# Gated cross-attention block: starting an item's exponentials at 24 of its 32 maxima

## What was changed

The turns of an item begin when 24 of its maxima are known; the last eight are taken in the first four turns of its own step, two a turn, and the other 12 turns take the first 24 maxima of the next item. The second half's maximum is computed, transposed in turn 5, split and moved within the item's own step, before turn 8, which reads it. Some projections move by one turn. In the last step the four-bank ("deep") scheme for scores begins at turn 7 instead of turn 1.

```diff
-MAXIMA_OF = (2, 1, 3, 3, 3, 3, 3, 0, 0, 2, 3, 3, 3, 3, 0, 0)
-SPREAD = ((0, 0, 0, 0), (0, 0, 0, 1), (0, 1, 0, 1), (0, 1, 1, 1))
+EARLY = 24
+LATE = A_TURNS - EARLY
...
-            def maxima_of_first_heads(n, first):
-                maxima(n, first, HALF)
-                new_maximum(n, 0)
+            def maxima_from(i, first, last):
+                if first < LATE:
+                    maxima(i, EARLY + first, EARLY + min(last, LATE))
+                if last > LATE:
+                    maxima(i + 1, max(first, LATE) - LATE, last - LATE)
...
                 normalise(m)
-                maxima(n, 0, 3)
+                maxima_from(i, 0, 3)
                 merge(f, 1 - p)
-                maxima(n, 3, 12)
+                maxima_from(i, 3, 8)
+                new_maximum(i, 1)
+                maxima_from(i, 8, 9)
                 q_rest(m)
-                maxima(n, 12, 15)
+                maxima_from(i, 9, 11)
+                minus_maximum(i, 1)
+                maxima_from(i, 11, 13)
                 k_rest(m, 0)
-                maxima_of_first_heads(n, 15)
-                maxima(n, 16, 18)
+                maxima_from(i, 13, 16)
                 k_rest(m, 1)
                 residual(f, 1 - p)
-                maxima(n, 18, 20)
+                maxima_from(i, 16, 24)
+                new_maximum(n, 0)
+                round_hidden(f, 0)
+                maxima_from(i, 24, 28)
                 minus_maximum(n, 0)
-                maxima(n, 20, 26)
-                round_hidden(f, 0)
-                maxima(n, 26, 32)
-                new_maximum(n, 1)
                 round_hidden(f, 1)
-                minus_maximum(n, 1)
+                maxima_from(i, 28, 32)
                 output(f)
...
-            maxima(0, 24, 32)
+            maxima(0, 21, EARLY)
+
+            normalise(2)
+            maxima_from(0, 0, 8)
             new_maximum(0, 1)
+            maxima_from(0, 8, 9)
+            q_rest(2)
+            maxima_from(0, 9, 11)
             minus_maximum(0, 1)
...
             f, last = 2 * rounds, 2 * rounds + 1
+            maxima(last, EARLY, EARLY + 3)
             merge(f, 0)
+            maxima(last, EARLY + 3, A_TURNS)
+            new_maximum(last, 1)
+            minus_maximum(last, 1)
             residual(f, 0)
...
-                if deep and u == 1:
+                deep = deep and u >= 7
+                if deep and u == 7:
                     pe.wait_ge(mx_done, (i + 1) * A_TURNS)
...
+                def one_maximum():
+                    nonlocal made
+                    if made < LATE:
+                        scores_for_maxima(i, p, EARLY + made, EARLY + made + 1)
+                    elif ahead:
+                        scores_for_maxima(n, 1 - p, made - LATE, made - LATE + 1)
+                    made += 1
                 for u in range(B_TURNS):
-                    share = SPREAD[MAXIMA_OF[u]]
                     scores(i, p, u, 0, not ahead)
-                    some_maxima(share[0])
                     scores(i, p, u, 1, not ahead)
-                    some_maxima(share[1])
+                    one_maximum()
...
+                    if u == 5:
+                        m_transposed(i, 1, *((qr_done, m + 1) if ahead else (mr_done, 2 * i + 1)))
...
-                        if u == 9:
+                        if u == 13:
                             m_transposed(n, 0, gate_done, n + 1)
...
-                    if ahead and u == B_TURNS - 1:
-                        m_transposed(n, 1, mr_done, 2 * n + 1)
-                    some_maxima(share[2])
                     if u > 0:
                         values(i, p, u - 1)
-                    some_maxima(share[3])
+                    one_maximum()
...
-            scores_for_maxima(0, 0, HALF + 8, A_TURNS)
-            m_transposed(0, 1, kr_done, 4)
+            scores_for_maxima(0, 0, HALF + 5, EARLY)
             step(0, 0, finish=False)
```

More of the change, by code:

```diff
@@ L550, in probabilities @@
                     sc.wait_ge(b_filled, 2 * (i * B_TURNS + u) + half + 1)
-                    bank = abank[half][:] if deep and u % 2 == 1 else bpair[:, half]
+                    bank = abank[half][:] if deep and u >= 7 and u % 2 == 1 else bpair[:, half]
                     nc.scalar.activation(pT[:, u % 2, half * 512:(half + 1) * 512], bank, ACT.Exp
@@ L586, in step @@
                     probabilities(i, u, not ahead)
-                    if u == 0:
+                    if u == 6:
                         shrink(i, p)
@@ L599, in step @@
                             q_middle(m)
+                        if u == 6:
                             k_high(m, 0)
-                        if u == 6:
+                        if u == 7:
                             k_middle(m, 0)
                             k_high(m, 1)
-                        if u == 7:
+                        if u == 8:
                             k_middle(m, 1)
-                        if u == 8:
+                        if u == 9:
                             gate_tanh(n, 1 - p)
@@ L865, in _ @@
             q_rest(1)
-            maxima_of_first_heads(0, 4)
-            maxima(0, 16, 20)
+            maxima(0, 4, HALF)
+            new_maximum(0, 0)
+            maxima(0, 16, 18)
             minus_maximum(0, 0)
@@ L874, in _ @@
             k_rest(1, 0)
-            maxima(0, 20, 24)
+            maxima(0, 18, 21)
             k_rest(1, 1)
-            maxima(0, 24, 32)
+            maxima(0, 21, EARLY)
+            normalise(2)
+            maxima_from(0, 0, 8)
             new_maximum(0, 1)
+            maxima_from(0, 8, 9)
+            q_rest(2)
+            maxima_from(0, 9, 11)
             minus_maximum(0, 1)
[L881 to L884, removed]
+            maxima_from(0, 11, 13)
             k_rest(2, 0)
-            maxima_of_first_heads(1, 15)
-            maxima(1, 16, 18)
+            maxima_from(0, 13, 16)
             k_rest(2, 1)
@@ L912, in _ @@
             ts(beta[:], bw[:, 4, FT:], cst[:, 9:10], None, ALU.mult).then_inc(const_done, 1)
-            maxima(1, 18, 20)
+            maxima_from(0, 16, 24)
+            new_maximum(1, 0)
+            maxima_from(0, 24, 28)
             minus_maximum(1, 0)
-            maxima(1, 20, 32)
-            new_maximum(1, 1)
-            minus_maximum(1, 1)
+            maxima_from(0, 28, 32)
             rounds = round_count(dve)
@@ L1016, in scores @@
                     pe.wait_ge(mrow_in[u // 8], 48 * (i + 1))
-                if deep and u == 1:
+                deep = deep and u >= 7
+                if deep and u == 7:
                     pe.wait_ge(mx_done, (i + 1) * A_TURNS)
                 else:
-                    after(pe, p_done, 2 * (i * B_TURNS + u - (1 if deep and u > 1 else 0)) + half - 1)
+                    after(pe, p_done, 2 * (i * B_TURNS + u - (1 if deep else 0)) + half - 1)
                 bank = abank[half] if deep and u % 2 == 1 else bpair[:, half]
@@ L1097, in step @@
                 made = 0
-                def some_maxima(count):
+                def one_maximum():
                     nonlocal made
-                    if ahead:
-                        scores_for_maxima(n, 1 - p, made, made + count)
-                        made += count
+                    if made < LATE:
[3 more added lines that the diff above has]
+                    made += 1
                 for u in range(B_TURNS):
-                    share = SPREAD[MAXIMA_OF[u]]
                     scores(i, p, u, 0, not ahead)
-                    some_maxima(share[0])
                     scores(i, p, u, 1, not ahead)
-                    some_maxima(share[1])
+                    one_maximum()
                     if ahead:
                         if u == 0:
-                            v_rows(n, 1 - p, 0, mr_done, 2 * i + 2)
+                            v_rows(n, 1 - p, 0, *((mr_done, 2 * i + 1) if finish else (kr_done, 4)))
                         if u == 1:
@@ L1120, in step @@
                             q_heads(m, p)
-                        if u == 5:
-                            k_heads(m, p, 0, qr_done, m + 1)
+                    if u == 5:
+                        m_transposed(i, 1, *((qr_done, m + 1) if ahead else (mr_done, 2 * i + 1)))
+                    if ahead:
                         if u == 6:
+                            k_heads(m, p, 0, mr_done, 2 * i + 2)
+                        if u == 7:
                             k_heads(m, p, 1, kr_done, 2 * m + 1)
-                        if u == 7:
+                        if u == 8:
                             gate_rows(n, 1 - p, kr_done, 2 * m + 2)
-                        if u == 9:
+                        if u == 13:
                             m_transposed(n, 0, gate_done, n + 1)
@@ L1168, in _ @@
             pe.wait_ge(ones_in, 2 * 2 * 16)
-            scores_for_maxima(0, 0, 0, HALF + 4)
+            scores_for_maxima(0, 0, 0, HALF + 2)
             m_transposed(0, 0, qr_done, 2)
             k_heads(1, 1, 0, mr_done, 1)
```

(5 more changed lines are left out.)

## What the kernel has to compute

```python
h = rmsnorm(layernorm(x), norm_w)
q, k, v = h @ wq.T, ctx @ wk.T, ctx @ wv.T            # 16 heads of 16
a = softmax(where(mask, q . k * 16**-0.5, -inf))      # over the keys, per head
x = x + tanh(g_xattn) * sigmoid(h @ wg.T) * ((a . v) @ wo.T)
u = fake_quant(layernorm(x), s1)                      # 4 bits
hid = fake_quant(relu(u @ W1_q.T + b1_q), s2)
out = x + tanh(g_ffn) * (hid @ W2_q.T + b2_q)
```

## Where the time went without the edit

| What | Value |
|---|---|
| Median of 3 runs (lowest to highest) | 288.31 us (288.22 to 289.06) |
| Span of the profiled execution | 286.9 us |
| Busy: TensorE, VectorE, ScalarE, GpSimd | 205.9, 186.5, 120.9, 54.2 us |
| Chain that ended last: TensorE, VectorE, DMA issue on SyncE, issue | 39%, 32%, 11%, 9% of the span |
| VectorE maxima (line 721) | 128 in all, 70.2 us busy, 571 ns each |
| First scores of steps 0, 1 and 3 | 67.48, 116.76 and 226.88 us |
| Small row moves, issue to landing (`qst`) | 2.6 us, median |

### One profiled run, no edit

One profiled execution on the slowest core, in us unless ns is written; L12 is line 12 of the kernel. 1 busy time (PEld: TensorE's weight loads), 2 busy tenths in 40 slices (PEclk: granted clock), 3 DMA queues, 4 the chain that ended last, 5 costly groups with the idle time before them and its releaser, 6 DMA issues.

```text
span 286.9 us, 4708 instructions
## 1 busy us (share of the span) xinstructions
PE 205.9 (72%) x1336; PEld 109.0 (38%) x1336; DVE 186.5 (65%) x463; ACT 120.9 (42%) x239; POOL 54.2 (19%) x59
## 2 busy tenths in 40 slices
PE   0666656736498879878976989788689789960733
PEld 0433412204154423545433445454344444350521
DVE  5527589499965798775587868646878527247451
ACT  2132210202245456636353756354448577860140
POOL 5652010189501200010230001111300011000030
PEclk9999975766869999999996999799979999997597
DMA  6765895065710081373128017130370021000000
GB/s 214 254 186 143 109 133 145 21 95 108 106 48 1 23 128 22 75 93 96 37 67 102 3 33 164 47 96 0 81 91 2 3 74 39 0 2 1 0 38 37
DMA packets 19719, 20.91 MB, mean 73 GB/s; under 512 B 2612, under 2 KB 16846, under 8 KB 19438
## 3 DMA queue, kind: packets, MB, share of 16 engines
q1 hardware_dynamic: 18942, 17.33, 31.3%
q0 software_dynamic: 752, 3.28, 3.1%
HBM read 8.83 MB, written 1.07 MB: 34 GB/s over the span
## 4 chain that ended last, share of the span: by engine, by line
PE 39%; DVE 32%; SPq 11%; issue 9%; DMA 4%; ACT 3%; POOL 1%; DVEq 0%; ACTq 0%; POOLq 0%
PE oacc L1035 8%; PE abank L1008 7%; DVE mx L721 6%; PE fbank L969 5%; PE bpair L1023 4%; SPq L311 4%; PE ebank L1091 3%; SPq L316 2%; DVE mold L669 2%; PE ebank L1064 2%; DMA tab_d<-tabi 2%; DVE mp L744 1%; DVE hf L670 1%; DVE kr L714 1%; DVE hq L669 1%
## 5 line engine op out<-in xcount | busy, mean ns | idle before, releaser
L721 DVE TENSOR_REDUCE mx<-abank 128x1 f32<-128x401 f32 x128 | 70.2, 571 | 33.1 <-PE abank L1008 31.2
L552 ACT ACTIVATE pT<-bpair 128x512 f32<-128x512 f32 x112 | 60.9, 597 | 59.7 <-PE bpair L1023 59.2
L1008 PE MATMUL abank<-kst,qst 97*128 97x401 bf16 x128 | 48.4, 386 | 18.0 <-DVE mx L721 17.0
L1035 PE MATMUL oacc<-pT,vaug 128*32 128x256 f32 x512 | 42.7, 407 | 0.4 <-ACT pT L552 0.4
L1023 PE MATMUL bpair<-qst,kst 100*128 100x256 bf16 x224 | 37.7, 290 | 1.1 <-issue 0.7
L1008 PEld LDWEIGHTS abank<-kst,qst 97*128 97x128 bf16 x128 | 13.2, 103 | 47.7 <-DVE mx L721 35.5
L1023 PEld LDWEIGHTS bpair<-qst,kst 100*128 100x128 bf16 x224 | 20.9, 102 | 16.1 <-ACT pT L552 6.7
L969 PE MATMUL fbank<-cT,wa 128*128 128x401 f32 x40 | 18.7, 596 | 7.4 <-DVE kr L714 3.1
L464 POOL DMA_DIRECT2D out_dram<-osb x4 | 2.5, 616 | 87.7 <-DVE osb L793 87.7
L978 PE MATMUL fbank<-wa,cT 128*128 128x256 f32 (+1 forms) x64 | 16.9, 404 | 2.5 <-DVE kr L714 1.3
L1035 PEld LDWEIGHTS oacc<-pT,vaug 128*32 128x32 f32 x512 | 10.7, 110 | 18.4 <-issue 10.9
(11 more groups left out here) (160 smaller groups left out, 295.6 us busy)
## 6 DMA issues: line engine op xcount, KB each, us to landing
kst<-kp SPq DMA_DIRECT2D x54, 128.0 KB, 4.3
qst<-qp SPq DMA_DIRECT2D x54, 64.0 KB, 2.6
cT<-ctxT_dram SPq DMA_DIRECT2D x6, 401.0 KB, 3.4
xs<-x_dram SPq DMA_DIRECT2D x6, 256.0 KB, 2.7
w1f<-w1T_dram POOLq DMA_DIRECT2D x1, 1024.0 KB, 5.0
w2f<-w2T_dram POOLq DMA_DIRECT2D x1, 1024.0 KB, 7.2
xres<-x_dram SPq DMA_DIRECT2D x4, 256.0 KB, 2.7
out_dram<-osb POOLq DMA_DIRECT2D x4, 256.0 KB, 3.0
```

What stands on the lines that cost most here:

```text
L552: nc.scalar.activation(pT[:, u % 2, half * 512:(half + 1) * 512], bank, ACT.Exp).then_inc(p_done, 1)
L721: nc.vector.tensor_reduce(mx[:, t * HEADS + h:t * HEADS + h + 1], abank[w % 2][:, 0:CH], AX.X, ALU.max).then_inc(mx_done, 1)
L1008: mm(abank[w % 2][:, 0:CH], qst[p][0:ROWS_A, h, t * P:(t + 1) * P], kst[p][0:ROWS_A, h, 0:CH], start=True, stop=True).then_inc(a_filled, 1)
L1035: last = mm(oacc[32 * s:32 * s + VW, g * TOK:(g + 1) * TOK], vaug[p][:, t, 4 * g + s], pT[:, u % 2, s * TOK:(s + 1) * TOK], start=(t == 0) ...
```

## Measured

Slower: a run takes 3.6% more time than it did.

The changed kernel takes 298.91 us (298.58 to 300.81) against 288.56 us for the kernel before on the same chip: 1.036 times as long, interval 1.031 to 1.041. The change makes it slower by about 10 us. The profiled execution has a span of 297.5 us against 286.9.

A forecast was written before the change was run, and what follows sets the result against it. No engine was taken as full: TensorE and VectorE hand two score banks to and fro, one standing still at three places. Sum: -10.6 + 4 + 1.5 - 3 + 7 = -1.1 us, so 287.2 us; range 282.5 to 292.5 us.

The forecast's parts named there:

- at the start: Item 0's last eight maxima and two slow chains drop out, so VectorE reads its next maximum 10.6 us earlier.
- two value projections: After the start, two projections hidden in the old gap (1.93 and 2.10 us) lie in the open: 4 us back.
- at the end of step 0: The next item's first maxima rows, split only after 28 maxima, cost about 1.5 us more.
- at the ends of the steps: Waits for the rounded hidden layer and transposed maxima go: about 1 us at each of three ends, 3 us gained.
- in the last step: Eight maxima, a merge, one pair of banks and a wait for the second half's chain cost 7 us more.
- The strongest way to slower: The residual's load, queued behind late rows, delays each residual by 1.5 us and the tail by 2, giving 292 us.
- The wait for the second half's rows: Last step: transpose, four small VectorE operations, three issues and a landing take some 7 us, 4 hidden: 3 us more.
- The other part: Last step: eight maxima, a merge between them and seven turns on one pair of banks cost about 4 us.

The follow-up runs named there:

- even spread alone: The kernel before with two maxima a turn, all 32 of an item still taken a step ahead: 307.48 us, ratio 1.059.
- early start alone: The changed kernel with the old counts of maxima per turn in steps 0 to 2: 297.98 us, ratio 1.024.

## Review

### Why the prediction was wrong

The prediction was 287.2 us, 1.1 us faster, from five terms: -10.6 at the start, +4 for two value projections that lose their cover, +1.5 at the end of step 0, -3 at the ends of the steps, +7 in the last step. Measured: about 10 us slower, 298.91 against 288.56 us.

Told by the first scores of steps 1 and 3, the forecast was 6.1 us gained up to step 1 (-10.6, +4, +1.5 and one of the three ends); measured was 1.2 us lost (117.94 against 116.76 us). For the two middle steps it was 2 us gained; measured were 4.1 lost. From there to the end it was 7 us lost; measured were 5.3. So the stretch of the start missed by 7.3 us and that of the middle steps by 6.1, and the last step was overpriced by 1.7.

**The main cause.** The change takes eight maxima out of the start, where leaving them out gained almost nothing, puts eight into the last step, where TensorE has to stand for them, and in the steps between, which take 32 as before, lets TensorE meet VectorE's long fixed stretches at a maximum. Of the 10.6 us that the span grew, counted from output copy to output copy, 5.3 lie in the last step and the tail, 4.5 in the two middle steps and 0.8 before the end of step 0. For the last step this is shown: with all the last item's maxima taken one step earlier, and its four-bank scheme from turn 1 again, it went back from 27.9 to 23.9 us and the tail from 37.3 to 35.9, and step 2 grew by 5.4 us. The eight maxima, with what hangs on them, cost about 5 us in each of the two places tried. For the middle steps the trace shows that TensorE's waiting grew, and on what; no run separates its causes.

**The start, the step that failed first.** The prediction had VectorE read its next maximum at 67.5 instead of 78.11 us, 10.6 us earlier, allowing one slow operation inside the normalising. The first scores did come near the 65 us forecast (64.00), but that maximum came at 75.01, 3.1 us earlier: three operations of 0.16 us in a quiet stretch took 5.38, 1.74 and 3.50 us. The two value projections, put at 4 us, then ate the lead: the second ran in the open from 75.94 to 79.67 us, at the lower level of TensorE's clock (granted 0.50, 1.2 GHz) after a wait of 7.10 us, and the exponentials of turn 2 came 1.4 us later than before. That the slow operations were held by GpSimd's rounding is shown: in the kernel before with no rounding, the two slow operations there fell from 4.92 and 3.82 us to 0.23 and 0.41, and the whole kernel took 280.97 us. The rounding is why the forecast gain did not come, but not why the changed kernel is slower: it holds both kernels. With no rounding in either kernel the changed one was still 9.0 us slower (one execution against two), and at turn 2 the two were about level (74.5 and 74.2 us, where the changed kernel's trace was 0.9 us late from before the change acts). So the early start itself was worth about 1 us there.

The lead of 4.6 us that the changed kernel had at turn 8 of step 0 was in part on loan, as two maxima and the gate projection (1.99 us) that the kernel before has ahead of that turn still stood behind it; at turn 9 it was 2.1 us, and at turn 10 it had turned into 1.7 us behind. VectorE's constants, 6.5 us in all, come after 16 maxima, and the even spread gives TensorE a maximum to hand over in turn 9, for which it waited 3.63 us; the kernel before has two turns without maxima there. With the old counts a turn, the changed kernel ended step 0 at 114.2 instead of 116.9 us. The prediction looked at the first stall and not at the next one that the lead would run into. Its 1.5 us for the next item's first rows at the end of step 0 were about right: TensorE waited 1.10 us for them.

**The ends of the steps, the other step that failed.** It forecast 1 us saved at each of three; the wait for the hidden layer stood at only two of them, as step 0 finishes no item. That wait did go, but a maximum that waits 2.12 us took its place at the end of step 2. Steps 1 and 2 grew by 2.2 and 2.3 us. TensorE's waits for a maximum rose from 4.6 to 23.0 us over the two, and those for the residual and the hidden layer, 8.3 us together, went. The same VectorE work has to be waited for, whichever instruction meets it: behind the residual TensorE stood 5.57 and 5.37 us at a maximum, where it had stood 3.28 and 3.22 for the residual itself. In step 1 that work also came later: the residual's result was ready 38.0 us after the output copy of the step before, against 36.6, and 16 maxima were left behind it instead of 14. In step 2 it was ready at about the same point (37.2 and 37.3 us), and the time was lost behind it.

Which part of the change costs the middle steps could not be split. The even spread alone lengthens them by 5.9 us, the early start alone by 3.6, both together by 2.3. That the even spread gives back part of what the early start costs is not shown, as the executions with the early start alone differ by up to 2.9 us, and the kernel with the even spread alone also has maxima in the two turns that covered the second half's chain. That the maxima in turns 14 and 15 were the cost fell: with those turns free again the steps took 60.0 and 57.7 us.

**The last step.** It was the largest loss in the forecast, +7, and it was too large: +4.3, and 1.0 in the tail. The wait for the second half's rows, put at 3 us, was 0.50 us: from the end of the last maximum (243.08 us) to the scores that use the rows (250.17) it took 7.1 us, the 7 that were estimated, but the turns ahead and the projection hid nearly all of it and not 4 us. The other part, put at 4 us for the eight maxima, the merge and the single pair of banks, came out at 3.8: the exponentials of turn 6 came 14.6 us after those of turn 0, against 10.8 before. I estimate about 1.5 us of that for the 3.4 us that TensorE spent at the lower level of its clock, which the prediction did not have; so the items that it named cost less than 4 us, and the match is partly luck. No run splits them.

**The strongest way to slower** named the residual's load behind the late rows, with 292 us. That stall exists: VectorE stood 6.99 us for it, once, in the last step, where most of it was hidden, and TensorE then waited 1.24 us for the residual's result at the start of the tail. In the middle steps of the changed kernel the load came in time; with the old counts of maxima a turn it held VectorE there for 2.47 and 2.12 us. It was the right place to look and a small part of the sum.

The sum should have started from what is conserved. The 128 maxima, at 571 ns each before and after, remain; the eight that leave the start come back in the last step, which the prediction did price, and a lead at the start counts only if nothing after it waits for the same engine.

### What to carry to other kernels

Moving work off the start of a pipeline gains only if the place it goes to has slack on both engines that hand it over; price the far end first, since the last step has no next item behind which to hide. When an engine has a long fixed stretch in its program order, try leaving the turns beside it free of hand-offs: beside the constants in step 0 the old, uneven counts ended the step 2.7 us earlier, while in the middle steps they gained nothing. When a lead is forecast, follow it to the next wait for the same engine before counting it.

### What the runs showed of the hardware

While GpSimd rounds the feed-forward weights, some VectorE operations on SBUF of a few elements last until GpSimd's own ends. In the changed kernel the timeline has, for GpSimd and VectorE:

```profile
61.59 5.41 POOL L450 TENSOR_SCALAR w1q<-w1f 128x2048 bf16<-128x2048 f32 x1
61.64 5.38 DVE L671 TENSOR_SCALAR rs<-rs 128x2 int32<-128x2 int32 x1
...
67.20 1.97 POOL L449 TENSOR_SCALAR w2f<-w2f,cst 128x2048 f32<-128x2048 f32 x1 [0.21 <-POOL w1q L450]
...
67.25 0.16 DVE L691 TENSOR_TENSOR rs<-rs 128x2 f32<-128x2 f32 x1
67.45 1.74 DVE L692 SCALAR_TENSOR_TENSOR rs<-rs 128x2 f32<-128x2 f32 x1
```

Two operations that start just after GpSimd's end with it: 67.02 against 67.00 us, and 69.19 against 69.17. Not all are held: the one at 67.25 us took 0.16 us, inside GpSimd's instruction as recorded. The maxima, read from PSUM, were not held: in the kernel before, eight in a row, the latter half beside GpSimd's first pass (59.34 to 61.31 us), took 4.27 us. The Trainium skill's page "SBUF — State Buffer" says under "Who interferes with whom" that the two engines share a pair of SBUF ports, held by whoever issues first for its whole instruction. The two pairs agree; the operation at 67.25 us does not, by GpSimd's recorded start, and the operation of 3.50 us ended at 72.91 us, inside a GpSimd instruction that is recorded from 69.27 to 74.63. Taking the rounding away was worth 9.3 us to the kernel before (280.97 against 290.31).
